# A top-k search that settles two bits a step with the expert weights turned between its steps, a first expert that runs inside the index stage, and gathers dealt out in twos and threes

## The chip, the cores and the metric

The kernel runs on one core of a Trainium2 chip. The metric is the device time of one execution in microseconds (us). A core has TensorE (PE in the rows; PEld is its weight load), VectorE (DVE), ScalarE (ACT), GpSimd (POOL) and SyncE (SP, which here only issues DMAs). Each takes its own instructions in their order and waits for the others by semaphores: an instruction that waits holds up all that stand behind it on its engine.

## The reference

The block is x + 0.5 FFN(LN(x)), then attention with relative positions, then once more x + 0.5 FFN(LN(x)). Only the expert layer (FFN), which runs twice, is touched by the change:

```
scores = jax.nn.softmax(xf @ gate_w.T, axis=-1)      # 4096 tokens, 8 experts
vals, idx = jax.lax.top_k(scores.T, k)               # k = 512 for each expert
kept_w = vals.T
kept_idx = idx.T
flat_idx = kept_idx.reshape(-1)
y = xf[flat_idx].reshape(k, n, d)                    # the gather, d = 128
...                                                  # layernorm of y, with ln_w and ln_b
h = jnp.einsum('knd,nfd->knf', y, fc1s) + b1s        # 128 -> 512
h = jax.nn.gelu(h, approximate=True)
out = jnp.einsum('knf,ndf->knd', h, fc2s) + b2s      # 512 -> 128
out = out * kept_w[..., None]
xf = xf.at[flat_idx].add(out.reshape(k * n, d))      # the scatter
```

## The kernel before

Every expert keeps the 512 tokens with the highest scores. The kernel finds, for all eight experts at once, the 512th highest score as a 30-bit pattern: the **search**. Scores stand as `score_t`, 16 partitions of 256 tokens for each expert. For each bit, from the highest, VectorE compares all scores with the candidate `cand` and counts the hits of each partition (L1302), TensorE adds the counts over an expert's 16 partitions by one matmul with the block matrix `same_bf` (L941), and VectorE keeps the bit or takes it back (L1304 to L1308). Five bits are written out in a hardware loop of six turns, with a shift of the bit constants at its end (L1309).

While the search runs, ScalarE writes the 32 normalised token tiles into `zt` (L727), from which the table for the gathers is stored, and then scales `x_sb` in place to the residual (L732), which is stored as the start of the sum `total`. In the first layer the result goes to `x_mid`, in the second to `out_dram`. SyncE issues the loads of the raw weights `raw1` and `raw2` (4 MB), the table and the residual.

After the search VectorE works out how many ties to keep, and where each slot lies (L1314 to L1339). Then comes the **index stage**: for each expert `passed_of(e)` (TensorE L954, VectorE L1345) and `index_of(e)` (TensorE L965 and L967, VectorE L1350) turn counts into 512 token numbers.

Then comes the **expert stage**. An expert's rows come by four gathers (L570), each an indirect DMA of 128 rows. TensorE turns the raw weights of expert e+1 (`turn_weights`, L989, two banks each read by ScalarE in `weights`, L739 and L741) and its gathered rows (`turn_rows`, L997), VectorE scales them into `yT` (L1382). `first_half` is four matmuls (L1006), each followed by a GELU on ScalarE (L751); `second_half` is sixteen matmuls (L1016); VectorE's `scale` adds the bias and multiplies by the kept score (L1367, L1370) into one of two buffers `osb`; four scatters (L581), indirect DMAs that add to `total`, end the expert. Each scatter of an expert waits for all scatters of the expert before it to have landed, since two experts may hold the same token. GpSimd issues all gathers and scatters: first the gathers of experts 0 to 3, then in turn the scatters of expert e and the gathers of expert e+4.

TensorE's order is written by hand: the whole index stage, the weights and rows of expert 0, and then for each e `first_half(e)`, `turn_weights(e + 1)`, `turn_rows(e + 1)`, `second_half(e)`. VectorE has in the same way `rows_in(e + 1)` ahead of `scale(e)`.

## Time and profile before

| | us |
|---|---|
| median of 3 runs | 843.13 (841.69 to 845.27) |
| profiled execution, its own time | 844.42 |
| span of its trace | 842.7 |
| TensorE, VectorE, ScalarE, GpSimd busy | 602.6, 474.5, 290.2, 231.0 |

In the trace the first expert layer ends with its last scatter at 194 us, attention takes the stretch from there to about 650 us, and the second expert layer the rest. Of the times below, those over 640 belong to the second layer. A row of a timeline gives the start, the duration, the engine, the line and the operation; what stands in brackets is how long the engine had been idle and what ended that.

### The profile page before, as it was taken

The numbers are of one execution on the slowest core, as the hardware profiler recorded it, in microseconds if no ns is written. First come the engines' busy times: TensorE is split into PE (matmuls) and PEld (weight loads), VectorE is DVE, ScalarE is ACT, GpSimd is POOL, SyncE is SP. The second block draws the span as 40 slices with busy tenths as digits, with TensorE's granted clock in tenths as the row PEclk, the third lists the DMA queues.
The fourth block names the chain that finished last, engine by engine and source line by source line (L and its number), as shares of the span: only waits on it lengthen the run. The fifth ranks groups of instructions, "written<-read, shape, count | busy, mean of one in ns | idle before, by whom it ended". The sixth has DMA issues, their size and how long they took to land.

```text
span 842.7 us, 24933 instructions
## 1 busy us (share of the span) xinstructions
PE 602.6 (72%) x10750; PEld 465.7 (55%) x10750; DVE 474.5 (56%) x1504; ACT 290.2 (34%) x454; POOL 231.0 (27%) x236
## 2 busy tenths in 40 slices
PE   6214999721755789998999989899878312999750
PEld 2102566510333679887888878788766101567540
DVE  6776232153741658686868776768769777222210
ACT  3940234250443233433333424233321770143310
POOL 2301567764334000000000000005130000748863
PEclk9655699975785689999999999999997755599985
DMA  5095123326398847473757464545352651213332
GB/s 139 3 264 149 47 33 46 38 26 162 112 222 240 135 52 118 65 124 59 111 73 117 66 117 66 100 81 117 82 123 60 200 173 32 50 23 43 46 28 19
DMA packets 104603, 79.29 MB, mean 94 GB/s; under 512 B 25753, under 2 KB 97586, under 8 KB 104370
## 3 DMA queue, kind: packets, MB, share of 16 engines
q1 hardware_dynamic: 91042, 62.78, 36.2%
q0 software_dynamic: 13440, 14.95, 11.1%
q8 instruction: 84, 1.38, 0.8%
q14 instruction: 21, 0.17, 0.1%
q10 hardware_dynamic: 16, 0.00, 0.0%
HBM read 50.64 MB, written 27.01 MB: 92 GB/s over the span
## 4 chain that ended last, share of the span: by engine, by line
PE 49%; POOL 15%; DVE 13%; issue 11%; DMA 7%; ACT 2%; SPq 1%; DVEq 0%; POOLq 0%; ACTq 0%
PE banks L1077 12%; PE banks L1144 7%; PE banks L1134 6%; PE banks L1103 6%; POOL out_dram L581 5%; PE banks L1080 5%; POOL x_mid L581 5%; POOL arena L570 3%; DMA key_parts<-arena 3%; DMA x_mid<-arena 2%; PE banks L1095 2%; DVE arena L1440 1%; PE banks L1006 1%; PE banks L954 1%; PE banks L941 1%
## 5 line engine op out<-in xcount | busy, mean ns | idle before, releaser
L820 ACT ACTIVATE arena<-banks 128x1024 f32<-128x1024 f32 x96 | 101.7, 1059 | 196.4 <-PE banks L1103 196.4
L1440 DVE TRANSPOSE_TENSOR_REDUCE arena<-banks 128x32 f32<-128x1024 f32 x96 | 120.2, 1252 | 39.4 <-PE banks L1080 32.7
L1077 PE MATMUL banks<-arena 128*128 128x32 bf16 x3072 | 126.5, 194 | 11.3 <-DMA arena<-key_parts 4.7
L1077 PEld LDWEIGHTS banks<-arena 128*128 128x128 bf16 x3072 | 106.0, 100 | 33.6 <-issue 29.7
L570 POOL DMA_INDIRECT arena<-table,arena x64 | 61.7, 965 | 114.3 <-DVE arena L1350 95.4
L1080 PE MATMUL banks<-arena 96*128 96x64 bf16 x1536 | 80.7, 197 | 5.2 <-issue 5.2
L630 POOL COPY arena<-arena 128x576 f32<-128x576 f32 x8 | 5.3, 668 | 285.9 <-PE banks L1134 283.0
L751 ACT ACTIVATE arena<-banks,arena 128x512 f32<-128x512 f32 x64 | 44.1, 688 | 95.0 <-PE banks L1006 95.0
L1144 PE MATMUL banks<-arena 128*32 128x128 f32 x1536 | 64.5, 304 | 4.0 <-issue 3.9
L1006 PE MATMUL banks<-arena 128*128 128x512 f32 x128 | 65.5, 649 | 1.8 <-DVE arena L1382 1.8
L1080 PEld LDWEIGHTS banks<-arena 96*128 96x128 bf16 x1536 | 61.8, 100 | 5.5 <-issue 5.5
L1103 PE MATMUL banks<-arena 128*128 128x64 bf16 x1536 | 63.0, 195 | 1.8 <-issue 1.8
L1016 PE MATMUL banks<-arena 128*128 128x128 f32 x512 | 62.9, 283 | 1.6 <-ACT arena L751 1.6
L1016 PEld LDWEIGHTS banks<-arena 128*128 128x128 f32 x512 | 61.5, 200 | 3.2 <-ACT arena L751 3.2
L1103 PEld LDWEIGHTS banks<-arena 128*128 128x128 bf16 x1536 | 60.4, 99 | 3.9 <-issue 2.2
L941 PE MATMUL banks<-arena 128*128 128x1 bf16 x60 | 11.2, 186 | 66.2 <-DVE arena L1302 66.2
L581 POOL DMA_INDIRECT out_dram<-arena x32 | 50.3, 1571 | 25.9 <-DVE arena L1370 9.7
L581 POOL DMA_INDIRECT x_mid<-arena x32 | 50.2, 1568 | 24.9 <-DVE arena L1370 8.9
L1134 PE MATMUL banks<-arena 128*9 128x128 f32 x1536 | 53.9, 282 | 3.0 <-DVE arena L1469 1.2
L1144 PEld LDWEIGHTS banks<-arena 128*32 128x32 f32 x1536 | 48.1, 113 | 8.5 <-issue 6.0
L1382 DVE TENSOR_SCALAR arena<-banks,arena 128x512 f32<-128x512 f32 x16 | 13.0, 811 | 68.1 <-PE banks L997 68.1
L1367 DVE TENSOR_TENSOR arena<-banks,arena 128x512 f32<-128x512 f32 x16 | 11.1, 693 | 69.3 <-DMA x_mid<-arena 26.6
(196 smaller groups left out, 912.7 us busy)
## 6 DMA issues: line engine op xcount, KB each, us to landing
query_parts<-arena SPq DMA_DIRECT2D x8, 768.0 KB, 5.3
arena<-query_parts SPq DMA_DIRECT2D x16, 384.0 KB
table<-arena SPq DMA_DIRECT2D x2, 2176.0 KB, 11.8
arena<-in_L_ffn_fc2s_dram SPq DMA_DIRECT2D x4, 1024.0 KB, 10.4
arena<-query_parts SPq DMA_DIRECT2D x16, 256.0 KB
arena<-query_parts SPq DMA_DIRECT2D x32, 128.0 KB
key_parts<-arena SPq DMA_DIRECT2D x8, 384.0 KB, 6.1
arena<-query_parts SPq DMA_DIRECT2D x16, 192.0 KB
```

Source lines behind the costliest of these rows:

```text
L570: pool.indirect_dma_start(out=rows[:, s, :], out_offset=None, in_=table[n], in_offset=bass.IndirectOffsetOnAxis(ap=idx[:, s:s + 1], axis=0 ...
L581: pool.indirect_dma_start(out=total[n], out_offset=bass.IndirectOffsetOnAxis(ap=idx[:, s:s + 1], axis=0), in_=osb[:, e % 2, j, :], in_offs ...
L751: nc.scalar.activation(hT[:, e % 2, c, :], psum[:, H_B[k % 2], :], ACT.Gelu_apprx_tanh, bias=b1T[:, e * NC + c:e * NC + c + 1]).then_inc(s ...
L820: nc.scalar.activation(dst, psum[:, 2 * r:2 * r + 2, :].rearrange("p u (h n) -> p u h n", h=H), ACT.Exp, scale=HD ** -0.5).then_inc(s_prob, 1)
L1006: pe.matmul(psum[:, H_B[k % 2], :], w1T[:, e, P * c:P * c + P], yT[:, e % 2, :], start=True, stop=True).then_inc(s_h, 1)
L1016: last = pe.matmul(o, hT[:, e % 2, c, P * j:P * j + P], w2T[:, e, c, :], start=(c == 0), stop=(c == NC - 1))
L1077: pe.matmul(sc[:, :, 2 * a:2 * a + 2], rel_k[:, y:y + P], q_st[:, r, :, q0 + 2 * a:q0 + 2 * a + 2], start=(a == 0), stop=False, skip_group ...
L1080: last = pe.matmul(sc[:, 2 * g:2 * g + 2, :], k_two[0:96, r, g, L * b + P * kb:L * b + P * kb + P], q_two[0:96, r, g, :, q0:q0 + 32], star ...
L1103: last = pe.matmul(psum[:, 2 * (s % 3) + u, 64 * g:64 * g + 64], m_wts[:, s % 3, col:col + 1].to_broadcast([P, P]), eye2, start=False, sto ...
L1134: end = pe.matmul(psum[32 * j:32 * j + HD + 1, bank, P * u:P * u + P], v_pair[:, buffer, 2 * batch + kb, 4 * u + j, :], probs[:, blk, H * ...
L1144: end = pe.matmul(psum[32 * j:32 * j + 32, bank, P * u:P * u + P], rel_v[:, HD * x:HD * x + 32], probs[:, blk, :, q0:q0 + 4], start=(kb == ...
L1440: step(v.tensor_reduce(mp, psum[:, 2 * (s % 3):2 * (s % 3) + 2, :].rearrange("p u (h n) -> p (u h) n", n=32), AX.X, ALU.max, apply_transpo ...
```

## The change

It has four parts, and all of them stand in both expert layers.

1. The search takes 15 steps of two bits. Each step compares the scores with three candidates (L1335 of the new kernel), sums three counts by one matmul (L967) and works out which of them fail (L1344, L1346, L1348). The hardware loop is gone, and the constants are written once at the start (`digit_tables`).
2. TensorE's `turn_weights(g)`, now one bank of four transposes, follows the count of each step, and ScalarE's copies stand between its token tiles: three tiles, one copy. So `zt` is complete only after the eleventh step. GpSimd scales `x_sb` to the residual (L582), behind that. The raw weights are loaded at the start in the first layer. The order on TensorE, before and then after:

```order
36 L941 MATMUL banks<-arena 128x1 [waits mask_counted]
37 L940 REGISTER_ALU
38 L941 MATMUL banks<-arena 128x1 [waits mask_counted]
39 L940 REGISTER_ALU
40 L941 MATMUL banks<-arena 128x1 [waits mask_counted]
```

```order
34 L967 MATMUL banks<-arena 128x3 [waits mask_counted]
35 L962 MATMUL banks<-arena 128x128 [waits transposed_bank_read,raw_weights_loaded0]
36 L962 MATMUL banks<-arena 128x128 x3
37 L967 MATMUL banks<-arena 128x3 [waits mask_counted]
38 L962 MATMUL banks<-arena 128x128 [waits transposed_bank_read,raw_weights_loaded0]
39 L962 MATMUL banks<-arena 128x128 x3
```

Each count is now followed by four transposes of a weight bank, which wait for the weights and for ScalarE's reading of the bank before.

3. Expert 0 runs inside the index stage: `turn_rows(0)` and `first_half(0)` stand behind `index_of(4)`, `second_half(0)` and `scale(0)` behind `index_of(5)`. An output is scaled and released to the scatters in two halves. All experts but the first share one pair of output banks.
4. The gathers behind the first 16 are dealt out by `GATHERED`: 2, 3, 3, 3, 3 and 2 after the scatters of experts 0 to 5. So the four gathers of one expert may stand behind the scatters of different experts.

GpSimd's order from the scatters of expert 3 on, before (L570 gathers, L581 scatters), and from the scatters of expert 4 on, after (L592 gathers, L604 scatters), both in the first layer:

```order
54 L581 DMA x_mid<-arena 4096x128 [waits scattered,out_scaled]
55 L581 DMA x_mid<-arena 4096x128 x3
56 L570 DMA arena<-table,arena 128x136 [waits indices_ready]
57 L570 DMA arena<-table,arena 128x136 x3
58 L581 DMA x_mid<-arena 4096x128 [waits scattered,out_scaled]
59 L581 DMA x_mid<-arena 4096x128 x3
```

```order
70 L604 DMA x_mid<-arena 4096x128
71 L592 DMA arena<-table,arena 128x136
72 L592 DMA arena<-table,arena 128x136 [waits indices_ready]
73 L592 DMA arena<-table,arena 128x136
74 L604 DMA x_mid<-arena 4096x128 [waits scattered,out_scaled]
75 L604 DMA x_mid<-arena 4096x128
76 L604 DMA x_mid<-arena 4096x128 [waits out_scaled]
77 L604 DMA x_mid<-arena 4096x128
78 L592 DMA arena<-table,arena 128x136 x2
79 L604 DMA x_mid<-arena 4096x128 [waits scattered,out_scaled]
```

Before, all gathers are issued once the scatters of expert 3 are. Now row 71 is the last gather of expert 6 and stands behind the scatters of expert 4; rows 72 and 73 and both of row 78 are those of expert 7, the last two behind the scatters of expert 5.

TensorE's order around experts 5 and 6, after (L1018 is `first_half`, L1009 `turn_rows`, L1030 `second_half`):

```order
201 L1018 MATMUL banks<-arena 128x512 [waits gelu_ready,yT_ready]
202 L1018 MATMUL banks<-arena 128x512 [waits gelu_ready] x3
203 L1009 MATMUL banks<-arena 128x128 [waits yT_ready,rows_gathered6]
204 L1009 MATMUL banks<-arena 128x128 x3
205 L1030 MATMUL banks<-arena 128x128 [waits out_scaled,gelu_ready]
206 L1030 MATMUL banks<-arena 128x128 x7
207 L1030 MATMUL banks<-arena 128x128 [waits out_scaled]
208 L1030 MATMUL banks<-arena 128x128 x7
```

The weights are gone from between the two halves, and the rows of the next expert have kept their place ahead of the second half.

The diff, cut to its core:

```diff
@@ gpsimd @@
+                pool.wait_ge(s_res, n + 1)
+                pool.wait_ge(s_z, 2 * n + 2)
+                for t in range(NT):
+                    last = pool.tensor_scalar(x_sb[:, t, :], x_sb[:, t, :], res_scale[:, t:t + 1], res_bias[:, t:t + 1],
+                                              ALU.mult, ALU.add)
+                last.then_inc(s_init, 1)
...
-                AHEAD = 4
-                for e in range(AHEAD):
-                    gather(e)
+                for s in range(GATHERED[0]):
+                    gather(s)
                 pool.wait_ge(s_acc, 16 * (n + 1))
                 for e in range(E):
                     scatter(e)
-                    if e + AHEAD < E:
-                        gather(e + AHEAD)
+                    for s in range(GATHERED[e], GATHERED[e + 1]):
+                        gather(s)
@@ constants @@
+        INDEXED = 4
+        GATHERED = (16, 18, 21, 24, 27, 30, 32, 32, 32)
@@ scalar @@
+                for g in range(NWB):
+                    for t in range(3 * g, min(3 * g + 3, NT)):
+                        last = nc.scalar.activation(zt[:, t, 0:D], x_sb[:, t, :], ACT.Identity,
+                                                    bias=row_bias[:, t:t + 1], scale=row_scale[:, t:t + 1])
+                        if t == NT - 1:
+                            last.then_inc(s_z, 1)
+                    weights(g)
@@ tensor @@
+                for k in range(DIGITS):
+                    pe.wait_ge(s_mask, n * DIGITS + k + 1)
+                    pe.matmul(psum[:, B_CNT, 0:3], same_bf, lane_cnt[:, 0:3], start=True, stop=True).then_inc(s_cnt, 1)
+                    turn_weights(k)
+                turn_weights(NWB - 1)
...
                 for e in range(E):
+                    if e + 1 < E:
+                        passed_of(e + 1)
+                    index_of(e)
+                    if e == INDEXED:
+                        turn_rows(0)
+                        first_half(0)
+                    if e == INDEXED + 1:
+                        second_half(0)
+                turn_rows(1)
+                for e in range(1, E):
                     first_half(e)
                     if e + 1 < E:
-                        turn_weights(e + 1)
                         turn_rows(e + 1)
                     second_half(e)
@@ vector @@
+                for k in range(DIGITS):
+                    now = tries[:, 0] if k == 0 else cand3
+                    for j in range(3):
+                        last = v.tensor_scalar(marks[j], score_t, now[:, j:j + 1].bitcast(F32), None, ALU.is_ge, ALU.add,
+                                               accum_out=lane_cnt[:, j:j + 1])
+                    last.then_inc(s_mask, 1)
+                    top = now[:, 2:3]
+                    if k + 1 < DIGITS:
+                        step(v.tensor_tensor(seen3, top.to_broadcast([P, 3]), tries[:, k + 1], ALU.bitwise_xor))
...
+                    dve.wait_ge(s_cnt, n * DIGITS + k + 1)
+                    step(v.scalar_tensor_tensor(out=fails, in0=psum[:, B_CNT, 0:3], scalar=float(CAP),
+                                                in1=undo[:, k], op0=ALU.is_lt, op1=ALU.mult))
+                    step(v.tensor_reduce(flip, fails, AX.X, ALU.bitwise_xor))
+                    if k + 1 < DIGITS:
+                        step(v.tensor_tensor(cand3, seen3, flip.to_broadcast([P, 3]), ALU.bitwise_xor))
...
+                    for h in range(2):
+                        dve.wait_ge(s_o, 2 * (n * E + e) + h + 1)
+                        pair_of = slice(2 * h, 2 * h + 2)
+                        step(v.tensor_tensor(osb[:, e % 2, pair_of], out_bank(e, h)[:, 0:2 * P].rearrange("p (j d) -> p j d", j=2),
+                                             b2_all[:, e].unsqueeze(1).to_broadcast([P, 2, D]), ALU.add))
```

## Rows read from the trace of the kernel before

**Rows 1.** Page, the chain that ended last, shares of the span by engine

```profile
PE 49%; POOL 15%; DVE 13%; issue 11%; DMA 7%; ACT 2%; SPq 1%; DVEq 0%; POOLq 0%; ACTq 0%
```

**Rows 2.** Timeline of VectorE, second layer: search's first compare, last bit, what follows

```profile
667.63 0.48 DVE L1302 TENSOR_SCALAR_CACHE_REDUCE arena<-arena 128x256 bf16<-128x256 f32 x1 [0.25 <-DVE arena L1292]
...
704.13 0.48 DVE L1302 TENSOR_SCALAR_CACHE_REDUCE arena<-arena 128x256 bf16<-128x256 f32 x1
...
704.54 0.15 DVE L1304 TENSOR_TENSOR arena<-arena 128x1 int32<-128x1 int32 x1
704.90 0.16 DVE L1306 SCALAR_TENSOR_TENSOR arena<-banks,arena 128x1 int32<-128x1 f32 x1 [0.21 <-PE banks L941]
705.10 0.16 DVE L1308 TENSOR_TENSOR arena<-arena 128x1 int32<-128x1 int32 x1
...
705.69 0.48 DVE L1314 TENSOR_SCALAR_CACHE_REDUCE arena<-arena 128x256 bf16<-128x256 f32 x1 [0.23 <-DVE arena L1309]
```

**Rows 3.** Timeline of VectorE, first layer: the search's first compare, and what follows it

```profile
29.10 0.48 DVE L1302 TENSOR_SCALAR_CACHE_REDUCE arena<-arena 128x256 bf16<-128x256 f32 x1 [0.25 <-DVE arena L1292]
...
31.62 0.47 DVE L1308 TENSOR_TENSOR arena<-arena 128x1 int32<-128x1 int32 x1
...
68.56 0.48 DVE L1314 TENSOR_SCALAR_CACHE_REDUCE arena<-arena 128x256 bf16<-128x256 f32 x1 [0.23 <-DVE arena L1309]
```

**Rows 4.** Groups by form on GpSimd (busy us, mean ns, idle before)

```profile
L547 POOL TENSOR_TENSOR arena<-arena 8x384 f32<-8x384 f32 x1 | 0.9, 856 | 0.1
...
L510 POOL TENSOR_SCALAR_AFFINE_SELECT arena<-arena 128x128 f32<-128x128 f32 x1 | 0.3, 289 | 0.2 <-POOL arena L509 0.2
```

**Rows 5.** Timeline of GpSimd, second layer: gathers (L570) and scatters (L581)

```profile
717.16 1.05 POOL L570 DMA_INDIRECT arena<-table,arena  x1 [50.31 <-DVE arena L1350]
...
746.71 1.63 POOL L581 DMA_INDIRECT out_dram<-arena  x1 [9.71 <-DVE arena L1370]
...
754.25 1.01 POOL L570 DMA_INDIRECT arena<-table,arena  x1 [0.30 <-issue]
...
759.35 1.62 POOL L581 DMA_INDIRECT out_dram<-arena  x1 [0.30 <-issue]
...
802.90 1.56 POOL L581 DMA_INDIRECT out_dram<-arena  x1 [0.30 <-issue]
807.10 1.55 POOL L581 DMA_INDIRECT out_dram<-arena  x1 [2.63 <-DMA out_dram<-arena]
...
832.02 1.56 POOL L581 DMA_INDIRECT out_dram<-arena  x1 [0.30 <-issue]
```

**Rows 6.** The line of the gathers from 700 us: from issue to landing

```profile
DMA to landing us min/median/max: 2.4/2.6/3.6
```

**Rows 7.** The line of VectorE's compares in the index stage, second layer: ns, starts

```profile
L1345 DVE TENSOR_TENSOR arena<-banks,arena x8: 691/691/692, 714.2 to 726.3; 128x512 bf16<-128x512 f32 x8
```

**Rows 8.** Chain that ended last, second layer: first half of expert 0

```profile
732.14 6.56 PE banks L1006 x8
```

**Rows 9.** Timeline of TensorE, second layer, second half 0, first half 1, rows 7, second half 6

```profile
740.49 3.74 PE L1016 MATMUL banks<-arena 128*128 128x128 f32 x32
744.06 3.79 PE L1006 MATMUL banks<-arena 128*128 128x512 f32 x8
...
798.48 0.66 PE L997 MATMUL banks<-arena 128*128 128x128 f32 x4 [3.84 <-DMA arena<-table,arena]
798.97 5.37 PE L1016 MATMUL banks<-arena 128*128 128x128 f32 x32
```

**Rows 10.** Timeline of ScalarE, second layer: last GELU of expert 1

```profile
747.89 0.69 ACT L751 ACTIVATE arena<-banks,arena 128x512 f32<-128x512 f32 x1 [0.17 <-PE banks L1006]
```

**Rows 11.** Timeline of VectorE: scaling the outputs of expert 0

```profile
744.26 0.69 DVE L1367 TENSOR_TENSOR arena<-banks,arena 128x512 f32<-128x512 f32 x1 [2.76 <-PE banks L1016]
744.99 0.88 DVE L1370 TENSOR_SCALAR arena<-arena 128x128 f32<-128x128 f32 x4
```

**Rows 12.** Stretches: us, then busy us (count) for PE, PEld, DVE, ACT, POOL; PEclk, DMA share, GB/s

```profile
800.00:802.00 2.00, 2.00 (x11) 2.00 (x11) 0.00 (x0) 0.00 (x0) 1.69 (x2) 0.50 0.39 34
```

More of the change, by code:

```diff
@@ L138, in macaron_block @@
         cand, flip, seen = (place(1)[0].bitcast(I32) for _ in range(3))
-        bits = place(UNROLL + 1)[0].bitcast(I32)
-        lane_cnt = place(1)[0].bitcast(BF16)
+        cand3, seen3, fails = (place(3)[0].bitcast(I32) for _ in range(3))
+        lane_cnt = place(2)[0].bitcast(BF16)
         lane_tot = place(1)[0].bitcast(BF16)
@@ L207, in macaron_block @@
         s_b2 = sem("second_biases_loaded")
[L208 removed]
+        s_raw = [sem(f"raw_weights_loaded{h}") for h in range(2)]
         s_x = [sem(f"x_loaded{c}") for c in range(4)]
@@ L1287, in expert_layer @@
                                 ALU.mult).then_inc(s_scored, 1)
-                step(v.memset(cand, 1 << (SCORE_BITS - 1)))
-                for u in range(UNROLL + 1):
-                    last = v.memset(bits[:, u:u + 1], 1 << (SCORE_BITS - 1 - u))
                 dve.wait_ge(s_scT, n + 1)
@@ L1382, in rows_in @@
                     v.tensor_scalar(yT[:, e % 2, :], tr_bank(tr + k), lnw, lnb, ALU.mult, ALU.add).then_inc(s_yT, 1)
-                rows_in(0)
+                passed_of(0)
                 for e in range(E):
+                    if e + 1 < E:
+                        passed_of(e + 1)
+                    index_of(e)
+                    if e == INDEXED:
+                        rows_in(0)
+                    if e == INDEXED + 1:
+                        scale(0)
+                rows_in(1)
+                for e in range(1, E):
                     if e + 1 < E:
```

173 lines of the change are left out of this document (78 added, 95 removed).

## The prediction

> **What bounds the kernel now.** I read the chain that ended last first, then its three stretches. TensorE holds half of the chain, GpSimd 15% [rows 1]; that share is an average. Attention, in which TensorE is the bound, is not touched. In each expert layer two stretches count. The search is a chain between VectorE and TensorE: from its first compare to the first instruction behind it 38.06 us in the second layer [rows 2] and 39.46 us in the first [rows 3]. The expert stage is GpSimd's issue of gathers and scatters. From the first gather (G, 717.16) to the end of the last scatter's issue (832.02 plus 1.86, one scatter and the pause behind it) are 116.7 us [rows 5]. I count from G: the first scatter starts at G + 29.6; four scatters take 7.54; the four gathers between sets take 5.10 (754.25 to 759.35), so one is 1.28; where no gathers are left, the next set waits until the last has landed: 802.90 + 1.86 to 807.10, 2.3 us [rows 5]. 29.6 + 8 x 7.5 + 4 x 5.1 + 3 x 2.3 = 116.9: this sum gives the stretch back, so I use it for the new order.
>
> **The search.** A bit costs 0.41 (compare) + 0.36 (count by TensorE and back) + 0.20 + 0.19 = 1.16 us, and each five bits 0.56 more for the shift and the loop, (38.06 - 30 x 1.16) / 6 [rows 2]. A step of two bits has two more compares (0.82), which cannot overlap on one engine, and a reduction over three values between the two small steps. The trace has none so small: it costs at least the 0.19 of the small steps beside it, at most the 0.41 of a pass over 256 values [rows 2]. I take 0.20, since three values are near one. So a step is 1.16 + 0.82 + 0.20 = 2.18 us, fifteen are 32.7, and the loop's share is gone. The weights turned between the counts don't show: four transposes are 0.66 us [rows 9], at half clock about twice that, and TensorE has 2.18 less the matmul. ScalarE's three tiles and copy fit a step too. If that cover fell, the excess would be paid fifteen times.
>
> GpSimd's residual pass is new beside the search. It can't begin before the last token tile, which now stands ahead of the eleventh weight bank: about 10.8 steps in, some 23.5 us after the first compare. A tile on GpSimd is bounded by a one-input pass over 128x128, 0.29 us, and by a two-input pass over 384 columns, 0.86 [rows 4]; one input and 128 columns is near the first, so I take 0.3, 10 us in all. It ends about when the search does, and its store lands long before the first scatter. What it costs is VectorE's time: in the first layer GpSimd's nine operations on the relative keys (L546 to L555, at most 0.86 each, so about 7 us or six bits) stand beside the search, which took 1.40 us longer than the second layer's, and a 0.16 us step took 0.47 [rows 2, 3]. That is 0.12 for each of the twelve two-input steps. About ten such steps lie under the new pass: 1.1 us in each layer; in the first, the old work still costs half of its 1.4. Bounds: 0, if the pass ends up in VectorE's gaps, and 0.31 x 10, or 3 us. (The Trainium skill, SBUF — State Buffer, section "Who interferes with whom", has VectorE's two-input instructions and GpSimd's reads on one exclusive port, so that the second waits for the end of the first. The stretched step agrees. By that rule alone each of the ten would wait for up to a whole GpSimd tile, an estimate of up to 3 us where I take 1.1.)
>
> Sum of the search: second layer 32.7 + 1.1 = 33.8 for 38.06, **-4.3**; first 32.7 + 0.7 + 1.1 = 34.5 for 39.46, **-5.0**. From its end to G nothing changes (705.69 to 717.16).
>
> **The start of the scatters.** The index sets come every 1.87 us (eight compares in 12.1, the first two closer) [rows 7], so `index_of(4)` is done at about G + 6.6, and the fourth gather, issued at G + 3.9, has landed at G + 6.5 [rows 6]. Turning the rows (1.1 at half clock), yT and hand-over (0.9): `first_half(0)` starts at G + 8.6 and takes, as in its cold run now, 6.6 [rows 8], with the last GELU G + 16. The next index set hides behind that; `second_half(0)` runs from G + 16.5, half of it 1.9 [rows 9], and from there to the scatter half a scaling (0.35 + 0.44) and 0.84 of hand-over, 1.7 [rows 5, 11]. So the data is there at G + 20.1, while sixteen gathers end at G + 20.4. The gathers become the bound: G + 20.4 instead of G + 29.6, **-9.2**. Removing the weights from this stage (eight transposes an expert) is worth nothing beyond that, since GpSimd's set (12.6) is longer than TensorE's.
>
> **The gaps between the sets.** Behind expert 0: `scale(0)` ends at G + 21.1, the last two index sets, the rows and yT of expert 1 bring its first half to G + 24.2; the last GELU comes 4.5 later (744.06 to 748.58) [rows 9, 10], then 1.9 + 1.7: G + 32.3. The scatters of expert 0 end at G + 27.9, so the gap is 4.4, not the 2.6 of two gathers. The next three gaps are three gathers each, 3.8.
>
> Then comes what I hold to be the decisive step. The rows of expert 6 are complete only with the gather behind the scatters of expert 4, and `turn_rows(6)` stands ahead of `second_half(5)` on TensorE. Queued behind it are that second half, and on VectorE `scale(5)` behind `rows_in(6)`; GpSimd waits for both. TensorE needs 8.2 us an expert (3.8 + 0.7 + 3.7) where GpSimd's set and gathers take 11.3, and these rows come a whole set later than those of expert 5, so it has been idle for some 10 us. Now it is idle for 3.84 us before 798.48, its granted clock then falls to 0.50 (1.2 GHz), and eleven passes take 2.0 us [rows 9, 12]; the 16 passes of half a second half, 1.9 us at full clock, so take 2.9. The gap: landing 2.5, rows 1.1, 2.9, then 1.7: **8.2**, where three gathers would be 3.8. For expert 7 the same: its last gather is the second behind the scatters of expert 5, `turn_rows(7)` stands ahead of `second_half(6)`, and TensorE has again idled for about 7 us: 1.3 + 2.5 + 1.1 + 2.9 + 1.7 = **9.5**, where two gathers would be 2.6. At full clock the two would be 6.6 and 7.9. The last gap is the landing, 2.3.
>
> The stage: 20.4 + 60 + 4.4 + 3 x 3.8 + 8.2 + 9.5 + 2.3 = 116.2 for 116.7: **-0.5** in the second layer; in the first, whose scatters start 0.7 earlier now, about +0.2. What the early start wins, the late gathers give back.
>
> **The sum.** (-4.3 - 0.5) + (-5.0 + 0.2) = -9.6. The profiled execution took 844.42 (span 842.7, 1.7 around it), which lies 1.3 over the median of the runs; 843.13 - 9.6 = 833.5.
>
> **The rivals.**
> A. The late gathers don't stall the scatters: TensorE is already past the wait, or landing is hidden. Then the two gaps are 3.8 and 2.6 and each layer wins 11.3 more: 833.5 - 22.6 = 811. For it speaks that in the trace TensorE and VectorE run ahead of GpSimd; against it the order on TensorE, in which the wait for the rows has the second half behind it.
> B. VectorE's step is dearer: the reduction at 0.41 (15 x 0.21 = 3.2) and the contention at 3 us instead of 1.1. That is 5.1 a layer: 843.7, no change.
> C. GpSimd's residual pass becomes the bound, and this ends slower. The gathers stand behind it in GpSimd's order. It begins 23.5 us after the first compare, and G comes at 33.8 + 11.5 = 45.3. So it decides from (45.3 - 23.5) / 32 = 0.68 us a tile. At the 0.86 of the dearest row it pushes G out by 5.7 us and VectorE is held for the whole rest of the search and beyond, 3 us more: +8.7 a layer, 833.5 + 17.4 = 851.
> D. The search doesn't do what it says: transposes of 1.3 us at half clock and ScalarE's copy of the bank before, each waiting for the other, stretch a step by 0.3. That is 4.5 a layer, 842.5. A weaker form is that the weights come late; each step waits for them on its own, so it would cost the lateness once.
> E. Both late gaps run at full clock: 3.2 less a layer, 827. It is the lower end of the forecast itself.
>
> **How the numbers follow.** The forecast, with its range of 825 to 840 (E and no contention below, 3 us of contention a layer above), has 0.72; A 0.10; B and D together 0.13; C 0.05. The range leaves out A and C and some of B: 822 to 842.5. About 0.5% (4 us) is what a measurement of this kernel can tell from no change. Faster than 839: nearly all of the forecast and A, 0.81; within it B, D and the forecast's edge, 0.14; slower 0.05. This wants the gaps to be right to a few us, which is why A, on the far side, isn't in the range.
>
> **What would show it.** Search: first compare to what follows 33 to 35 us, steps of 2.18. Residual pass on GpSimd: 0.3 us a tile, ended before G. First scatter at G + 20 to 21 with no wait. Gaps between sets near 4.4, 3.8, 3.8, 3.8, 8.2, 9.5, 2.3, with `turn_rows(6)` and `turn_rows(7)` released by a gather's landing. If the fifth and sixth gaps are short, A holds and the time is some 20 us lower; if G comes more than 12 us behind the search, C.

## The result, and the profile after

The changed kernel takes 839.18 us (median of 9 runs, 833.8 to 841.44) where the kernel before, beside it, takes 845.27 (9 runs, 840.67 to 847.99). The ratio is 0.9933, with a 95% interval of 0.9908 to 0.9959: faster by 0.7%, some 6 us, where 9.6 were forecast. The forecast of 833.5 was counted from the 843.13 of the three runs ahead of it; from there it is 4 us. The profiled execution took 837.61 us (before 844.42), its span is 835.9 (before 842.7). So the two traces differ by 6.8 us, and I split that.

The search came out nearly as forecast. Timeline of VectorE in the changed kernel, second layer: the search's first compare, one whole step, and what follows the last. The columns are start, duration, engine, line, operation, and idle time before it with what ended it:

```profile
663.18 0.48 DVE L1335 TENSOR_SCALAR_CACHE_REDUCE arena<-arena 128x256 bf16<-128x256 f32 x1
...
692.26 0.48 DVE L1335 TENSOR_SCALAR_CACHE_REDUCE arena<-arena 128x256 bf16<-128x256 f32 x1
...
693.47 0.16 DVE L1340 TENSOR_TENSOR arena<-arena 128x3 int32<-128x3 int32 x1
693.91 0.16 DVE L1344 SCALAR_TENSOR_TENSOR arena<-banks,arena 128x3 int32<-128x3 f32 x1 [0.28 <-PE banks L967]
694.10 0.16 DVE L1346 TENSOR_REDUCE arena<-arena 128x1 int32<-128x3 int32 x1
...
694.51 0.48 DVE L1335 TENSOR_SCALAR_CACHE_REDUCE arena<-arena 128x256 bf16<-128x256 f32 x1
...
696.75 0.48 DVE L1352 TENSOR_SCALAR_CACHE_REDUCE arena<-arena 128x256 bf16<-128x256 f32 x1
```

The search takes 33.57 us (663.18 to 696.75) where it took 38.06 [rows 2]: -4.5. In the first layer it takes 34.03 where it took 39.46 [rows 3]: -5.4. Three compares are 1.21, the count 0.44 (693.47 to 693.91), the reduction 0.19.

The expert stage did not. GpSimd in the changed kernel, second layer: residual pass (L582), gathers (L592) and scatters (L604), the first and last of each group:

```profile
687.37 15.24 POOL L582 TENSOR_SCALAR arena<-arena 128x128 f32<-128x128 f32 x32 [24.75 <-ACT arena L759]
708.52 1.07 POOL L592 DMA_INDIRECT arena<-table,arena  x1 [5.92 <-DVE arena L1388]
...
728.67 1.63 POOL L604 DMA_INDIRECT out_dram<-arena  x1 [0.30 <-issue]
...
736.19 1.01 POOL L592 DMA_INDIRECT arena<-table,arena  x1 [0.30 <-issue]
...
742.63 1.62 POOL L604 DMA_INDIRECT out_dram<-arena  x1 [4.15 <-DVE arena L1404]
...
784.32 1.01 POOL L592 DMA_INDIRECT arena<-table,arena  x1 [0.30 <-issue]
...
792.75 1.62 POOL L604 DMA_INDIRECT out_dram<-arena  x1 [4.90 <-DVE arena L1404]
...
800.31 1.01 POOL L592 DMA_INDIRECT arena<-table,arena  x1 [0.31 <-issue]
...
810.04 1.62 POOL L604 DMA_INDIRECT out_dram<-arena  x1 [7.45 <-DVE arena L1404]
...
825.27 1.55 POOL L604 DMA_INDIRECT out_dram<-arena  x1 [0.30 <-issue]
```

The first gather (G) is at 708.52 and the first scatter at 728.67, G + 20.2, with no wait but the pause of 0.30, where before it stood at G + 29.6 [rows 5]. Then the gaps between the sets of scatters, read as the start of the next set less the end of the last with its pause of 0.30, so that 736.19 to 742.63 is the first: 6.4, 3.8, 3.8, 3.8, 8.4, 9.7, 2.1 us (first layer 6.1, 3.9, 3.9, 3.9, 8.3, 9.5, 2.0). Three of them end on the scaled outputs (L1404), that is, GpSimd waits for TensorE and VectorE. The stage, from the first gather to the end of the last scatter's issue, takes 118.6 us (116.7 before) and 118.1 in the first layer (115.8 before).

What TensorE does at the two long gaps, second layer (L1009 `turn_rows`, L1030 `second_half`, L1018 `first_half`):

```profile
786.88 1.12 PE L1009 MATMUL banks<-arena 128*128 128x128 f32 x4 [10.71 <-DMA arena<-table,arena]
787.79 5.63 PE L1030 MATMUL banks<-arena 128*128 128x128 f32 x32
793.26 3.79 PE L1018 MATMUL banks<-arena 128*128 128x512 f32 x8
804.18 1.12 PE L1009 MATMUL banks<-arena 128*128 128x128 f32 x4 [7.14 <-DMA arena<-table,arena]
805.09 5.52 PE L1030 MATMUL banks<-arena 128*128 128x128 f32 x32
```

It is idle for 10.7 and 7.1 us until a gather has landed, and the second half, which needs no rows, stands behind. The second half then runs at half clock, to which the granted clock fell while TensorE idled (stretches of us; busy of PE, PEld, DVE, ACT, POOL, each with its count; granted clock; DMA):

```profile
785.00:787.00 2.00, 0.12 (x1) 0.12 (x2) 0.00 (x0) 0.00 (x0) 1.39 (x3) 0.50 0.26 49
787.00:789.00 2.00, 2.00 (x10) 2.00 (x11) 0.81 (x1) 0.00 (x0) 0.85 (x1) 0.50 0.27 70
```

The difference of the spans, -6.8 us, is then:

| | first layer | second layer | forecast |
|---|---|---|---|
| start to first compare | -0.4 | | 0 |
| search | -5.4 | -4.5 | -5.0, -4.3 |
| search to first gather | +0.3 | +0.3 | 0 |
| expert stage | +2.3 | +1.9 | +0.2, -0.5 |
| attention, up to the second search | | -1.2 | 0 |

### The profile page after: what moved, and what is told of

Its sections match the earlier page's. It is cut to its first block, busy times and chain, and to the rows that moved or that the text cites. A ratio compares the mean times of both kernels' runs of the same rounds, so it can differ in the third digit from the quotient of the medians.

```text
span 835.9 us, 24611 instructions
## 1 busy us (share of the span) xinstructions
PE 626.4 (75%) x10720; PEld 481.2 (58%) x10720; DVE 477.6 (57%) x1556; ACT 268.3 (32%) x390; POOL 263.7 (32%) x300
## 3 DMA queue, kind: packets, MB, share of 16 engines
q0 software_dynamic: 13440, 14.95, 10.8%
## 4 chain that ended last, share of the span: by engine, by line
PE 50%; DVE 18%; POOL 14%; issue 8%; DMA 6%; ACT 2%; SPq 1%; DVEq 0%; POOLq 0%; ACTq 0%
PE banks L1101 12%; PE banks L1168 7%; PE banks L1158 6%; PE banks L1127 6%; PE banks L1104 5%; POOL out_dram L604 5%; POOL x_mid L604 5%; DVE arena L1335 5%; PE banks L1030 3%; PE banks L1018 3%; DMA key_parts<-arena 3%; POOL arena L592 2%; DMA arena<-table,arena 2%; DVE arena L1483 2%; PE banks L1119 2%
## 5 line engine op out<-in xcount | busy, mean ns | idle before, releaser
L1101 PEld LDWEIGHTS banks<-arena 128*128 128x128 bf16 x3072 | 107.0, 101 | 35.3 <-issue 31.5
L1030 PE MATMUL banks<-arena 128*128 128x128 f32 x512 | 70.6, 304 | 3.6 <-ACT arena L770 3.6
L1030 PEld LDWEIGHTS banks<-arena 128*128 128x128 f32 x512 | 68.7, 219 | 6.7 <-ACT arena L770 6.7
L592 POOL DMA_INDIRECT arena<-table,arena x64 | 62.0, 970 | 30.8 <-issue 18.9
L1018 PE MATMUL banks<-arena 128*128 128x512 f32 x128 | 68.8, 677 | 3.6 <-DVE arena L1416 3.6
L1127 PE MATMUL banks<-arena 128*128 128x64 bf16 x1536 | 64.9, 196 | 6.4 <-issue 4.3
L1127 PEld LDWEIGHTS banks<-arena 128*128 128x128 bf16 x1536 | 61.9, 100 | 8.9 <-issue 4.8
L604 POOL DMA_INDIRECT out_dram<-arena x32 | 50.5, 1578 | 27.4 <-DVE arena L1404 16.5
L604 POOL DMA_INDIRECT x_mid<-arena x32 | 50.4, 1576 | 26.8 <-DVE arena L1404 15.8
L1009 PE MATMUL banks<-arena 128*128 128x128 f32 x64 | 13.5, 347 | 43.4 <-DMA arena<-table,arena 43.3
L1018 PEld LDWEIGHTS banks<-arena 128*128 128x128 f32 x128 | 23.8, 213 | 38.1 <-ACT arena L770 21.1
```

The lines of the kernel that those rows point to most:

```text
L592: pool.indirect_dma_start(out=rows[:, s, :], out_offset=None, in_=table[n], in_offset=bass.IndirectOffsetOnAxis(ap=idx[:, s:s + 1], axis=0 ...
L604: pool.indirect_dma_start(out=total[n], out_offset=bass.IndirectOffsetOnAxis(ap=idx[:, s:s + 1], axis=0), in_=osb[:, e % 2, j, :], in_offs ...
L1018: pe.matmul(psum[:, H_B[k % 2], :], w1T[:, e, P * c:P * c + P], yT[:, e % 2, :], start=True, stop=True).then_inc(s_h, 1)
L1030: last = pe.matmul(o, hT[:, e % 2, c, P * j:P * j + P], w2T[:, e, c, :], start=(c == 0), stop=(c == NC - 1))
L1101: pe.matmul(sc[:, :, 2 * a:2 * a + 2], rel_k[:, y:y + P], q_st[:, r, :, q0 + 2 * a:q0 + 2 * a + 2], start=(a == 0), stop=False, skip_group ...
L1127: last = pe.matmul(psum[:, 2 * (s % 3) + u, 64 * g:64 * g + 64], m_wts[:, s % 3, col:col + 1].to_broadcast([P, P]), eye2, start=False, sto ...
```

## The experiments

My theory: the late gaps come from the rows' lateness together with TensorE's order, so either an earlier dealing or another order takes them away; the first gap is TensorE's clock; the search stands for itself. The rivals are given with each run. All ratios are against the kernel before, on the same chip.

| | median us | ratio (95% interval) | stage, first and second layer |
|---|---|---|---|
| 1 four gathers each | 819.23 | 0.9713 (0.9624 to 0.9802) | 108.6, 108.4 |
| 2 rows complete one set earlier | 811.65 | 0.9609 (0.9527 to 0.9691) | 106.6, 105.7 |
| 3 second half first | 819.51 | 0.9715 (0.9635 to 0.9795) | 108.9, 109.5 |
| 4 dealing alone | 869.54 | 1.0322 (1.0231 to 1.0414) | 128.4, 127.8 |
| 5 search alone | 830.23 | 0.9831 (0.9756 to 0.9906) | 113.5, 116.3 |
| 6 residual on ScalarE | 845.34 | 0.9989 (0.9951 to 1.0027) | 122.5, 122.1 |
| 7 filler | 839.07 | 0.9916 (0.9873 to 0.9959) | 118.5, 117.5 |
| 8 expert 0 later | 837.46 | 0.9898 (0.9837 to 0.9959) | 118.1, 117.6 |
| 9 both mended | 815.41 | 0.9630 (0.9592 to 0.9668) | 107.1, 107.5 |
| 10 as 2, again | 814.14 | 0.9636 (0.9600 to 0.9671) | 106.5, 106.0 |
| 11 expert 0 behind the index stage | 823.99 | 0.9734 (0.9686 to 0.9781) | 111.2, 111.2 |

**1. The old dealing in the new kernel.**

```diff
-        GATHERED = (16, 18, 21, 24, 27, 30, 32, 32, 32)
+        GATHERED = (16, 20, 24, 28, 32, 32, 32, 32, 32)
```

> The changed kernel with one table of numbers altered: behind the sixteen gathers at the start, four gathers each after the scatters of experts 0 to 3, as the kernel before deals them, none after those of expert 4 and later. Theory (late rows hold up the second half): the gaps between the sets of scatters, 6.4, 3.9, 3.9, 3.9, 8.4, 9.7, 2.0 us in the changed kernel (38.2), become 6.4, three times 5.1, three times 2.3 (28.6): 9.6 us a layer, so 19 us faster than the changed kernel, near 820 us, with TensorE never idle behind a gather's landing in the late sets. Rival (the late gaps come from TensorE's cold clock or from the scatters' own landing, not from the rows): the three early gaps grow by 1.2 each, the late ones stay near 8: 4 us a layer slower, near 847 us.

The gaps are 6.2, 5.1, 5.1, 5.1, 2.2, 2.1, 2.2 in the first layer (sum 28.0, forecast 28.6), and their sum is 28.1 in the second. The stage is 9.5 and 10.2 us shorter than in the changed kernel, and the time lies some 20 us below the changed kernel's 839.18. So the change without its fourth part gains some 25 us, and the new dealing gives 20 of them back. TensorE waits for rows three times in the whole run, 2.1 us at most.

**2. Each expert's rows one set earlier.**

```diff
-        GATHERED = (16, 18, 21, 24, 27, 30, 32, 32, 32)
+        GATHERED = (16, 20, 23, 26, 30, 32, 32, 32, 32)
```

> The changed kernel with the table (16, 20, 23, 26, 30, 32): four, three, three, four and two gathers after the scatters of experts 0 to 4. The rows of expert 6 are complete behind the scatters of expert 3 and those of expert 7 behind those of expert 4, each one whole set earlier than in the changed kernel. Theory: expert 0's gap of 6.4 us is set by TensorE and hides four gathers (5.1); so the gaps are 6.4, 3.8, 3.8, 5.1, 2.6, 2.3, 2.3 (26.3) instead of 38.2: 11.9 us a layer, some 23 us faster than the changed kernel, near 816 us. Rival (what stalls is the order on TensorE and a late gather stalls it one set early too): the gap behind the scatters of expert 4 stays over 5 us, and this is no better than four gathers each.

The gaps are 6.1, 3.9, 3.8, 5.1, 2.6, 2.1, 2.2 in the first layer, and 25.5 in sum in the second. What TensorE waited for over the whole run, in the changed kernel (us in total, times, longest):

```profile
PE banks L1009 <- DMA arena<-table,arena: 43.3, 7, 10.8
```

and in this one:

```profile
PE banks L1009 <- DMA arena<-table,arena: 18.6, 7, 5.5
```

TensorE still waits for rows as many times, up to 5.5 us, and two second halves behind such a wait still take 5.3 and 5.4 us. It costs nothing, because the outputs it holds up are not due for one more set. Lateness by itself is no harm; lateness in the set that is next is. No version was faster (experiment 9 can't be told from it), and experiment 10 ran it again: 0.9636 (0.9600 to 0.9671), the narrower of the two intervals.

> The second experiment's kernel (four, three, three, four and two gathers after the scatters of experts 0 to 4) once more, beside the ninth on the same chip: 810 to 813 us, stages of 105.7 to 106.6 us, a ratio of 0.956 to 0.966 against the kernel before.

Its stages are 106.5 and 106.0; the median of 814.14 is 1 us over the span I gave for it, the ratio inside.

**3. The changed kernel's own dealing, other order.** TensorE here; VectorE has `scale(e)` ahead of `rows_in(e + 1)` in the same way.

```diff
                 for e in range(1, E):
                     first_half(e)
+                    if e in (5, 6):
+                        second_half(e)
                     if e + 1 < E:
                         turn_rows(e + 1)
-                    second_half(e)
+                    if e not in (5, 6):
+                        second_half(e)
```

> The changed kernel with its own dealing of gathers; only the order on TensorE and VectorE differs: for experts 5 and 6 the second half and the scaling stand ahead of the next expert's rows. Theory (order and late rows together make the two long gaps): the outputs of experts 5 and 6 are ready long before their turn, so the gap behind the scatters of expert 4 falls from 8.4 to the three gathers' 3.9 us. Expert 6's rows land 2.5 us after that; rows, first half, second half and scaling in series are 1.1 + 5.5 + 2 to 3 + 1.7 = 10 to 11 us and fit beside the scatters of expert 5 (7.5) and its two gathers (2.6), so the gap behind expert 5 falls from 9.7 to 3 to 5, and the one behind expert 6 grows from 2.0 to 2.3 to 5. In all 7 to 10 us a layer, 14 to 20 us faster than the changed kernel: 820 to 825 us. Rival (the rows' lateness alone decides, wherever the second half stands): under 2 us a layer.

The gaps behind experts 4, 5 and 6 are 3.8, 3.8, 2.7 (first layer) and 3.8, 3.7, 3.7, in place of 8.3, 9.5, 2.0 and 8.4, 9.7, 2.1. The stages are 9 us shorter each, and the time some 20 us. The rows are dealt out as late as before, so the rival, that their lateness alone decides, has fallen. It takes the late rows and the order together.

**4. The dealing alone, in the kernel before.** Same table and same `gather(s)` as in the change, nothing else.

```diff
-                AHEAD = 4
-                for e in range(AHEAD):
-                    gather(e)
+                for s in range(GATHERED[0]):
+                    gather(s)
...
-                    if e + AHEAD < E:
-                        gather(e + AHEAD)
+                    for s in range(GATHERED[e], GATHERED[e + 1]):
+                        gather(s)
```

> The kernel before with the new dealing of gathers as its only edit (two or three after each scatter set instead of four after each of the first four). Theory: the gaps of the kernel before, four of 5.1 and three of 2.3 (27.3 us), become 2.6 (or up to 4, where TensorE is not ready), 3.8, 3.8, 3.8, 8 to 10, 8 to 10, 2.3 (33 to 38): 5 to 10 us a layer slower, so 10 to 20 us slower than the kernel before, with the two long gaps in the places where the changed kernel has them. Rival (dealing by twos and threes evens the gaps and costs nothing): 2.6 + 4 x 3.8 + 2.6 + 2.3 = 22.7, 4 to 5 us a layer faster, some 9 us.

GpSimd, second layer, the scatters of expert 5 and of expert 6 with their first and last neighbours:

```profile
809.46 1.01 POOL L572 DMA_INDIRECT arena<-table,arena  x1 [0.30 <-issue]
...
819.88 1.62 POOL L583 DMA_INDIRECT out_dram<-arena  x1 [6.88 <-DVE arena L1371]
...
827.41 1.01 POOL L572 DMA_INDIRECT arena<-table,arena  x1 [0.30 <-issue]
...
839.72 1.62 POOL L583 DMA_INDIRECT out_dram<-arena  x1 [10.02 <-DVE arena L1371]
```

The two gaps are 10.4 and 12.3 us (first layer 10.8, 12.4), 2 to 3 more than in the changed kernel, since outputs are not released in halves here: a whole second half (4.9 and 5.5 us on TensorE) lies between the rows and the scatter. The stage grows by 12.6 and 11.1 us, and the time by 3.2%, more than the 5 to 10 us a layer and 10 to 20 us in all that I gave. The rival, a gain of 9 us, is far off.

**5. The search alone, in the kernel before.** L1335 to L1350 of the change and its matmul of three columns; weights, residual pass, expert 0 and gathers in their old places. TensorE's part:

```diff
-                with pe.Fori(0, SCORE_BITS // UNROLL) as i:
-                    for u in range(UNROLL):
-                        pe.wait_ge(s_mask, i * UNROLL + (n * SCORE_BITS + u + 1))
-                        pe.matmul(psum[:, B_CNT, 0:1], same_bf, lane_cnt[:, 0:1], start=True, stop=True).then_inc(s_cnt, 1)
+                for k in range(DIGITS):
+                    pe.wait_ge(s_mask, n * DIGITS + k + 1)
+                    pe.matmul(psum[:, B_CNT, 0:3], same_bf, lane_cnt[:, 0:3], start=True, stop=True).then_inc(s_cnt, 1)
```

> The kernel before with the two-bit search as its only edit: weights, residual pass, expert 0 and gathers stay where they were. Theory: the search is one chain between VectorE and TensorE, and what stood beside it in the changed kernel costs nearly nothing; so first compare to what follows takes 33.4 us or a little less (38.06 before in the second layer, 39.46 in the first), the stage behind it is unchanged, and the time falls by 4.5 to 6 us a layer, 10 us in all, a ratio near 0.988. Rival (the changed kernel's search owes its time to the transposes that keep TensorE in work between the counts, or the four transposes stretch each step): a step would differ from the 2.23 us of the changed kernel by over 0.05, that is 0.8 us a layer in either direction.

VectorE, second layer, one step (its L1313 is the compare):

```profile
686.92 0.48 DVE L1313 TENSOR_SCALAR_CACHE_REDUCE arena<-arena 128x256 bf16<-128x256 f32 x1
...
689.15 0.48 DVE L1313 TENSOR_SCALAR_CACHE_REDUCE arena<-arena 128x256 bf16<-128x256 f32 x1
```

A step is 2.23 us with nothing beside it, the search 33.41 and 33.85. In the changed kernel it is 33.57 and 34.03, so transposes, copies and residual pass cost it under 0.2 us together. The trace is 14.8 us shorter, of which the search is 10.3. The first layer's stage is another 2.3, and 2.0 of these are expert 0's first half. (The ratio's interval, 0.9756 to 0.9906, still holds the 0.988 that I gave.) TensorE there, in this run and then in the kernel before:

```profile
88.80 3.89 PE L1008 MATMUL banks<-arena 128*128 128x512 f32 x8 [0.91 <-DVE arena L1398]
```

```profile
95.08 5.93 PE L1006 MATMUL banks<-arena 128*128 128x512 f32 x8 [0.91 <-DVE arena L1382]
```

Between 88 and 90 us the granted clock was 0.96 in this run; in the kernel before it was still 0.50 two microseconds into that first half. TensorE's instructions in the index stage ahead of it are the same, and in the second layer of the same run the first scatter is at G + 29.3, as before (G + 29.6). Why the clock rose earlier there stays open.

**6. The residual pass on ScalarE**, behind its last weight copy.

```diff
-                for t in range(NT):
-                    last = pool.tensor_scalar(x_sb[:, t, :], x_sb[:, t, :], res_scale[:, t:t + 1], res_bias[:, t:t + 1],
-                                              ALU.mult, ALU.add)
...
+                for t in range(NT):
+                    last = nc.scalar.activation(x_sb[:, t, :], x_sb[:, t, :], ACT.Identity,
+                                                bias=res_bias[:, t:t + 1], scale=res_scale[:, t:t + 1])
```

> The changed kernel with the residual pass on ScalarE, behind its last weight copy, in place of GpSimd. Small-contention theory, from the trace of the changed kernel (one step of 2.33 us, the others under the pass 2.23 as without it; search end to first gather 0.3 longer than before): 0.1 us in the search and 0.3 behind it, 0.4 a layer, 0.8 us in all, which the timing can hardly tell and the trace can: the two parts are read there. The prediction's size: 1.1 us a layer in the search, so a search of 32.5 us instead of 33.6. Rival on the other side: ScalarE ends the pass later than GpSimd did and delays expert 0's GELUs; then the first scatter moves past 21 us behind the first gather.

In the search it saves 0.15 us a layer, and behind the search 0.3: 11.57 and 11.48 us to the first gather, as before. VectorE just behind the search, in the changed kernel (L1363, L1364) and here (one line less):

```profile
699.50 0.42 DVE L1363 TENSOR_TENSOR arena<-arena 128x256 bf16<-128x256 bf16 x1
699.95 0.82 DVE L1364 TENSOR_TENSOR_SCAN arena<-arena 128x256 f32<-128x256 f32 x1
```

```profile
702.19 0.29 DVE L1362 TENSOR_TENSOR arena<-arena 128x256 bf16<-128x256 bf16 x1
702.52 0.69 DVE L1363 TENSOR_TENSOR_SCAN arena<-arena 128x256 f32<-128x256 f32 x1
```

So GpSimd's pass costs VectorE 0.45 us a layer in all. But the kernel is slower than the changed one, and not by the GELUs, as my rival had it. ScalarE's pass ends at 77.5 us, 9 us later than GpSimd's (68.5). The residual's store, 2 MB, starts only then (77.46; 68.56 in the changed kernel), and the first gathers meet it. TensorE, first layer, and the stretches before, where the last three columns are clock, DMA share and GB/s:

```profile
85.18 1.11 PE L1008 MATMUL banks<-arena 128*128 128x128 f32 x4 [3.93 <-DMA arena<-table,arena]
```

```profile
80.00:82.00 2.00, 1.25 (x13) 0.93 (x12) 0.85 (x2) 0.00 (x0) 1.50 (x2) 0.50 1.00 278
82.00:84.00 2.00, 0.00 (x0) 0.00 (x0) 0.00 (x0) 0.00 (x0) 1.39 (x3) 0.50 1.04 307
```

`turn_rows(0)` waits 3.9 us for a landing (0.3 in the changed kernel), and the first scatter moves from G + 20.4 to G + 23.1. In the second layer it waits 3.8 us, and the first scatter moves from G + 20.2 to G + 24.1. The first GELU, at 89.3 us, waits in its turn for the first half that these rows held up, so ScalarE is not what delays it.

**7. Filler on TensorE** around the first gap. It adds matmuls into the bank `H_B[0]` and leaves nothing out.

```diff
+                def keep_busy(times):
+                    for _ in range(times):
+                        pe.matmul(psum[:, H_B[0], :], ones_bf, slots, start=True, stop=True)
```

> The changed kernel with extra bf16 matmuls of 128x512, whose results nothing reads: three behind each of the last two index sets, two between the second half of expert 0 and the rows of expert 1, three ahead of the first half of expert 1. It adds work and leaves none out. Clock theory of the first gap (expert 1's first half took 5.5 us at a falling clock where it takes 3.8 at the full one): the granted clock stays up, that first half takes 3.8 to 4.3 us, and although the filler itself adds up to 1 us to the chain, the gap behind the scatters of expert 0 falls from 6.1 and 6.4 to 4.5 to 5.5 us; about 1 us a layer. Rival (the gap is the order of work on TensorE and VectorE, not the clock): the first half still takes over 5 us or the gap grows by the filler's own time, to 7 or more. The late gaps (8.4, 9.6) stay as they are in both.

First half of expert 1 on TensorE, second layer, in the changed kernel and here:

```profile
732.23 6.13 PE L1018 MATMUL banks<-arena 128*128 128x512 f32 x8 [0.90 <-DVE arena L1416]
```

```profile
736.44 3.89 PE L1018 MATMUL banks<-arena 128*128 128x512 f32 x8 [0.26 <-DVE arena L1424]
```

and the stretch ahead of it, likewise:

```profile
730.00:732.00 2.00, 1.32 (x9) 0.88 (x7) 0.80 (x2) 0.00 (x0) 1.70 (x2) 0.58 0.36 33
```

```profile
734.00:736.00 2.00, 2.00 (x17) 1.28 (x15) 0.59 (x2) 0.00 (x0) 1.70 (x2) 1.00 0.38 34
```

The clock theory holds on the first half: with TensorE kept busy the clock stays at 1.00, and it takes 3.9 us in place of 6.1 (first layer 3.9 in place of 5.5). My size for the gap was wrong: it fell only from 6.1 and 6.4 to 6.0 and 5.9, since that first half now started 1.6 and 1.7 us later (G + 26.1 and G + 25.4, from G + 24.5 and G + 23.7), where I had given the filler 1. The filler made 1.5 and 1.0 of it; the rest was there when expert 0's second half began, ahead of the first filler. In both kernels the scatters of expert 1 start 4.1 us (first layer) and 4.3 us (second) behind the end of that first half, so its start and its duration together set the gap.

**8. Expert 0 two index sets later.**

```diff
-        INDEXED = 4
+        INDEXED = 6
```

> The changed kernel with expert 0 placed two index sets later: rows and first half behind the seventh set, second half behind the eighth. Theory: TensorE has the same work up to the outputs of expert 1, so these come at the same time, 34 to 34.5 us after the first gather; the first scatter starts 3 to 4 us later (23.5 to 24.5 behind the first gather instead of 20.2 to 20.4), and the first gap shrinks by as much, from 6.1 or 6.4 to 2.6 to 3. The stage stays within 1 us a layer of the changed kernel's 118.1 and 118.6. Rival (the early start is worth what it moves): the gap stays near 6, and the stage is 3 to 4 us a layer longer, 7 us in all.

The first scatter is at G + 23.0 and G + 22.9, 2.6 and 2.7 us later where I gave 3 to 4, and the first gap 3.2 and 3.1. The stages, 118.1 and 117.6, are those of the changed kernel within 1 us. Scatter start and first gap are one quantity: expert 1's outputs.

**9. Order of 3 with a denser table.** GpSimd then waits for nothing in its first six gaps.

```diff
-        GATHERED = (16, 18, 21, 24, 27, 30, 32, 32, 32)
+        GATHERED = (16, 21, 23, 25, 28, 30, 32, 32, 32)
```

> The changed kernel with both the order of the third experiment (second half and scaling of experts 5 and 6 ahead of the next rows) and a new table (16, 21, 23, 25, 28, 30, 32): five, two, two, three, two and two gathers after the scatters of experts 0 to 5. Theory: GpSimd's issue is the only bound left; the first gap, which TensorE holds at 6.1 us, takes five gathers (6.4), the next ones 2.6, 2.6, 3.8, 2.6, 2.6, and the last waits for expert 7's outputs as in the third experiment, 2.7 to 3.7. Sum 24 us for 25.4 and 25.7 in the second experiment; the stage 104.5 a layer, 1 to 2 us under it each, so 2 to 4 us faster: 808 to 810 us. Rival: with expert 7's rows complete one set later than in the second experiment the last gap grows by more than the others shrink, and the two are equal or this is slower, 812 to 815.

The first six gaps came as forecast (6.4, 2.6, 2.6, 3.9, 2.6, 2.6), but the last was 5.3 and 6.6 where I gave 2.7 to 3.7, and the time 815 where I gave 808 to 810. TensorE, second layer, expert 7 in experiment 3 and here:

```profile
790.97 0.60 PE L1009 MATMUL banks<-arena 128*128 128x128 f32 x4
792.89 3.89 PE L1018 MATMUL banks<-arena 128*128 128x512 f32 x8 [1.32 <-DVE arena L1419]
```

```profile
788.22 1.12 PE L1009 MATMUL banks<-arena 128*128 128x128 f32 x4 [9.60 <-DMA arena<-table,arena]
790.24 6.62 PE L1018 MATMUL banks<-arena 128*128 128x512 f32 x8 [0.90 <-DVE arena L1419]
```

In 3 the late rows of expert 6 had kept TensorE at work until those of expert 7 were there. Here expert 6 was done early, TensorE idled 9.6 us, and expert 7's first half took 6.6 us instead of 3.9. The rival holds: this is no better than experiment 10 on the same chip (815.41 and 814.14).

**11. Expert 0 behind the index stage**, four gathers each as in experiment 1.

```diff
-        INDEXED = 4
+        INDEXED = 7
...
                         first_half(0)
                     if e == INDEXED + 1:
                         second_half(0)
+                second_half(0)
                 turn_rows(1)
```

> The first experiment's kernel (four gathers each after the scatters of experts 0 to 3) with expert 0 behind the whole index stage, as in the kernel before, while the weights stay between the counts. It prices the early start of expert 0 by itself. Theory: index sets every 1.87 us end near G + 12.6, rows and yT bring the first half to G + 14.8, and 6 + 0.5 + 1.9 + 1.7 bring the first scatter to G + 24.5 to 25.5 (20.2 to 20.6 in the first experiment); the first gap is again the four gathers' 5.1 instead of 6.2. The stage is 3 to 4 us a layer longer than the first experiment's 108.5, so 6 to 8 us slower than it, near 826 us. Rival (TensorE's total work sets expert 1 whatever the order, as in the eighth experiment): the stage is within 1 us of 108.5 and the time is 819 to 821.

The first scatter is at G + 24.2 and G + 24.1 (G + 24.5 to 25.5 expected), the first gap 5.2, the stage 111.2: 2.6 and 2.8 us a layer over experiment 1, a little under the 3 to 4 I gave. So of the 9.2 us by which the first scatter moved, expert 0's place made nearly 4, and of these 4 the first gap takes 1 back. The other 5 are not the weights alone. Expert 0's second half in this run, second layer:

```profile
724.00 3.84 PE L1030 MATMUL banks<-arena 128*128 128x128 f32 x32 [0.78 <-ACT arena L770]
```

From its start to the first scatter are 3.9 us (G is 703.80), where before they were 6.2 (740.49 to 746.71) [rows 5, 9]: the release in halves made 2.3 of the 5. The rest is mostly that no weights are turned ahead of expert 0's first half (2.0 us before), nor weights and rows ahead of its second.

## Why the prediction was wrong, and where it was right

The mechanism was right: an early start, given back by late gathers. The gain was not: it was put at 9.6 us where about 6 came. The prediction gave 0.81 to a time under 839 and 0.14 to one within some 4 us of the kernel before, and 839.18 falls just into the second. The step that failed is the gap behind expert 0, put at 4.4 us, with its first half at full clock. By its steps:

- **Search**: -4.3 and -5.0 forecast, -4.5 and -5.4 measured. Two errors cancelled, which is luck. A step is 2.23 us, not 2.18, since the count of three takes 0.44 and not 0.36 (15 x 0.05 = 0.8 a layer). Contention was priced at 1.1 us for the ten small steps under GpSimd's pass and is 0.15 (experiments 5 and 6). In the first layer the slow first steps remain, the two of 2.4 to 2.5 us, and they stand in experiment 5 as well: old work of GpSimd, 0.45 us, not the 0.7 forecast. (The Trainium skill, SBUF — State Buffer, section "Who interferes with whom", has GpSimd's reads and VectorE's two-input instructions exclude each other. Two instructions of VectorE were stretched by 0.13 us each under the pass, so that they meet is seen; an estimate of up to 3 us by that rule is not borne out.)
- **"From its end to G nothing changes"**: it grew by 0.3 us a layer. A tile of the residual pass takes 15.24 / 32 = 0.48 us, not 0.3, so that the pass runs on behind the search and stretches VectorE there (experiment 6). It still ended 6 us before G, and rival C, in which it delays G, did not happen.
- **First scatter at G + 20.4, bound by the gathers**: G + 20.4 and G + 20.2, with no wait. Right.
- **The gap behind expert 0, 4.4 us: this is the step that failed.** It is 6.1 and 6.4. Its chain of waits was right and one term was not. The start of expert 1's first half was right (G + 24.2 forecast, G + 24.5 and G + 23.7 measured), but its duration was taken from a row at full clock [rows 9], 3.8 us, with no reason given that the clock would be up in the new place, and it took 5.5 and 6.1. TensorE had behind expert 0's second half only two 32x512 matmuls, the one-column matmuls of the index sets and one set of transposes, then waited 0.9 us for yT, and the granted clock fell to 0.5. With the clock kept up it takes 3.9 (experiment 7). No run shows the gap itself at full clock and with this start; but since the scatters follow the end of that first half by a fixed 4.1 or 4.3 us, taking 1.6 and 2.2 us off leaves 4.5 and 4.2, the forecast. That is 1.7 and 2.0 us, 3.7 in all, the largest part of the miss.
- **The late gaps, 8.2 and 9.5**: 8.3 and 9.5 in the first layer, 8.4 and 9.7 in the second, released by a gather's landing, at half clock, as forecast. Rival A (no stall) and rival E (full clock) are out, and experiments 1, 2 and 3 show the cause from both sides.
- **The rest of the stage**: the eight sets of scatters take 60.2 us for 60.0, the last gap 2.0 for 2.3. Attention, which the change doesn't touch, was 1.2 us shorter in the profiled pair, and the start 0.4. I read nothing from that, since one and the same attention differs by more between the profiled runs of these kernels: from the end of the first stage to G of the second layer are 516.5 us in experiment 10 and 516.1 in experiment 2, with the same kernel, but 513.2 in experiment 1 and 517.7 in experiment 7, whose search is the same.
- **The sum**: it was right that the early start is given back by the late gathers (the layers win 8.5 and 9.4 us at the start, and lose 10.5 and 11.1 in the gaps). Some 4.5 us are missing in the two stages and 0.6 ahead of them; the search, attention and the start gave 2.2 us more than forecast, and 1.6 of these come from places that the change doesn't touch. So that the time still lies in the range is in part luck.

## What to carry to other kernels

When gathers or loads are dealt out more thinly, ask of every piece not whether it comes in time for its own use but what stands behind that use in the engine's order: a wait for the next expert's rows ahead of the present expert's second half cost 20 us here, with the rows dealt out late, and either a table with the rows one set earlier or the other order of two calls took it away. A stage bound by one engine's issue has a sum that can be written down gap by gap before the run, and experiments 1 and 2 came within 1 us a layer of it. Where a duration is borrowed from a row, look at what the engine does just before it in the new place: the duration holds only for the clock that the row had, and the same instructions may meet another clock there (3.9 us and 6.1 here).

## What the runs showed of the hardware

- The same first half took 3.8 to 3.9 us at a granted clock of 1.00 (2.4 GHz), and 5.5 to 6.6 where the clock had fallen towards 0.50 (1.2 GHz) ahead of it or in its first microseconds. What stood ahead in the changed kernel were two 32x512 matmuls, the one-column matmuls of the index sets, four transposes and a wait of 0.9 us; with 128x512 matmuls between them, and a wait of 0.3, the clock stayed.
- Moving a transfer can cost more than moving the work that feeds it saves: 2 MB of residual at 280 to 300 GB/s filled all DMA engines for about 7 us, and moved 9 us later it met the first gathers and held them up 3.9 us (experiment 6).
- Four transposes of a 128x128 block between two counts, with ScalarE's tiles and copies beside them, cost the chain between VectorE and TensorE nothing that can be read: the search of experiment 6, with them, took 33.88 and 33.43 us, and that of experiment 5, without, 33.85 and 33.41.
- A pass of GpSimd over 128x128 f32 with a scale and a bias for each partition took 0.48 us, ScalarE's 12.41 / 32 = 0.39.
